# Patch embedding of a two-layer image tower: six input transfers, an earlier row table, and an accumulator split over two banks

**Profile.** One profiled execution on the slowest core, in us unless ns is written; L12 is line 12 of the kernel. 1 busy time (PEld: TensorE's weight loads), 2 busy tenths in 40 slices (PEclk: granted clock), 3 DMA queues, 4 the chain that ended last, 5 costly groups with the idle time before them and its releaser, 6 DMA issues.

```text
span 63.9 us, 1193 instructions; the slowest of 8 cores (62.8 to 63.9 us)
## 1 busy us (share of the span) xinstructions
PE 55.1 (86%) x455; PEld 45.7 (71%) x455; DVE 27.6 (43%) x94; ACT 20.2 (32%) x58; POOL 14.4 (23%) x40
## 2 busy tenths in 40 slices
PE   4986089899999799999999999999999999999300
PEld 3653046597996676969859769999998998988000
DVE  1000001939969934248579762689415011000540
ACT  2500000244869973212508323902611011031000
POOL 6910007339507960121203100300000000000020
PEclk9999999999999999999999999999999999999975
DMA  0699999999889999999840000000000000000001
GB/s 0 146 288 158 217 338 339 318 316 296 272 295 308 359 369 297 374 302 318 268 155 31 5 0 0 0 0 10 0 0 0 0 0 0 0 0 0 0 0 51
DMA packets 2549, 9.32 MB, mean 146 GB/s; under 512 B 452, under 2 KB 880, under 8 KB 1776
## 3 DMA queue, kind: packets, MB, share of 16 engines
q1 hardware_dynamic: 2480, 9.19, 46.7%
q10 hardware_dynamic: 64, 0.06, 0.3%
HBM read 9.17 MB, written 0.08 MB: 145 GB/s over the span
## 4 chain that ended last, share of the span: by engine, by line
issue 33%; PE 33%; DVE 14%; DMA 11%; POOL 2%; ACT 1%; POOLq 1%; SPq 1%; DVEq 0%; ACTq 0%
DMA embed_sb<-in_embed 11%; PE psum L307 7%; PE psum L298 5%; PE psum L338 3%; PE psum L463 3%; DVE prodv L821 3%; PE psum L316 2%; POOL rstd L1002 2%; DVE prod L800 2%; DVE psum L802 2%; PE psum L358 2%; PE psum L323 1%; PE psum L505 1%; PE psum L472 1%; DVE on L912 1%
## 5 line engine op out<-in xcount | busy, mean ns | idle before, releaser
L580 PE MATMUL psum<-wide,w_sb 128*128 128x128 f32 x112 | 13.5, 275 | 0.0
L580 PEld LDWEIGHTS psum<-wide,w_sb 128*128 128x128 f32 x112 | 13.3, 192 | 0.3
L1002 POOL TENSOR_TENSOR rstd<-var,expo 76x1 f32<-76x1 f32 (+2 forms) x5 | 3.0, 605 | 31.8 <-DVE var L976 19.4
L298 PE MATMUL psum<-still 128*128 128x256 bf16 x55 | 8.9, 308 | 0.9 <-POOL still L1004 0.9
L298 PEld LDWEIGHTS psum<-still 128*128 128x128 bf16 x55 | 5.8, 112 | 2.4 <-POOL still L1004 0.9
L338 PE MATMUL psum<-embed_sb 128*76 128x256 f32 x12 | 3.3, 394 | 2.5 <-DMA embed_sb<-in_embed 2.5
L768 DVE BATCH_NORM_STATS2 stats<-psum 76x6 f32<-76x256 f32 x1 | 0.4, 428 | 9.9 <-PE psum L338 9.9
L598 PE MATMUL psum<-wo_sb,wide 128*76 128x256 f32 x16 | 4.4, 387 | 0.0
L338 PEld LDWEIGHTS psum<-embed_sb 128*76 128x76 f32 x12 | 1.5, 146 | 4.0 <-DMA embed_sb<-in_embed 3.3
L951 DVE TENSOR_TENSOR up_b<-psum,b_tok 128x76 f32<-128x76 f32 x5 | 1.2, 238 | 6.4 <-PE psum L580 6.0
L727 ACT ACTIVATE wide<-up_b 128x76 f32<-128x76 f32 x6 | 1.5, 264 | 7.0 <-DVE up_b L951 7.0
(11 more groups left out here) (192 smaller groups left out, 97.0 us busy)
## 6 DMA issues: line engine op xcount, KB each, us to landing
w_sb<-in_w SPq DMA_DIRECT2D x4, 1024.0 KB, 20.6
wl_sb<-in_wl SPq DMA_DIRECT2D x1, 1024.0 KB, 12.5
wo_sb<-in_wo SPq DMA_DIRECT2D x1, 1024.0 KB, 16.6
embed_sb<-in_embed SPq DMA_DIRECT2D x3, 332.0 KB, 7.0
wqkv_sb<-in_wqkv SPq DMA_DIRECT2D x3, 256.0 KB, 8.5
w_sb<-in_w SPq DMA_DIRECT2D x1, 640.0 KB, 10.5
const_sb<-in_const SPq DMA_DIRECT2D x1, 217.5 KB, 7.8
out<-y SPq DMA_DIRECT2D x1, 80.0 KB, 1.7
```

The lines of the kernel that those rows point to most:

```text
L298: mm(o, still[:, :].to_broadcast([P, P]), still[:, :].to_broadcast([P, WARM]), start=not started, stop=not started, skip_group_check=True)
L580: last = mm(o, w1_sb[:, f, c * NX + e, :], xm[:, e, c, :], start=(e == 0 and c == 0), stop=(f < FB and e == NX - 1 and c == EC - 1))
L1002: return tt(dst, x, exponents, ALU.pow)
```

**Starting point.**

| what | us |
|---|---|
| median of 3 runs | 65.68 (65.38 to 68.37) |
| the profiled execution, its own time | 65.72 |
| its span on the slowest core (core 5) | 63.9 |
| spans of the eight cores | 62.8 to 63.9 |

**Task.**

```
proj = einsum('bnd,ed->bne', patches, W) + b        # 768 pixels of a patch -> 256
h = concat([cls, proj], axis=1) + pos_embed
h = concat([cls_tok, h], axis=1)                    # 38 tokens an image, 76 a core
h = h + attn0(layernorm(h))                         # q, k, v from one layer norm
h = h + ffn0(layernorm(h)); h = h + attn1(layernorm(h)); h = h + moe1(layernorm(h))
```

**Modification.**

`embed` is loaded in six transfers of one chunk each instead of three of two. The row table's product follows the second chunk instead of the fourth. The accumulator is two tiles of 128 columns in two banks (1 and 2) instead of one of 256, so each chunk has a product for each half, and the two halves end with a signal each. VectorE takes the statistics of each half as its signal comes, and one aggregation joins them.

```diff
--- before.py
+++ after.py
@@ -51,8 +51,8 @@
 BP = 3
 FB = 6
 BR = BP * NX * FC
-TOK_LOADS = 3
-ROWS_AFTER = 3
+TOK_LOADS = (0, 1, 2, 3, 4, 5, 6)
+ROWS_AFTER = 1
 ROWS = 48
 LAMBDA_INIT = 0.8 - 0.6 * math.exp(-0.3 * 12)
 RMS_EPS, LN_EPS, LN_EPS_OUT = 1e-8, 1e-5, 1e-12
@@ -132,7 +132,7 @@
         hT = wide[:, (5 + NX) * EC:, :]
 
 
-        stats0 = sb("stats0", [P, 6])
+        stats0 = sb("stats0", [P, EC, 6])
         mean0 = sb("mean0", [P, 2])
         neg_mean0 = sb("neg_mean0", [P, 1])
         var0 = sb("var0", [P, 2])
@@ -218,7 +218,7 @@
 
         d_rows, d_const, d_w0, d_l1, d_small, d_b1, d_wo2, d_gamma, d_out = (
             sem(n) for n in ("d_rows", "d_const", "d_w0", "d_l1", "d_small", "d_b1", "d_wo2", "d_gamma", "d_out"))
-        d_embed = [sem(f"d_embed{i}") for i in range(TOK_LOADS)]
+        d_embed = [sem(f"d_embed{i}") for i in range(len(TOK_LOADS) - 1)]
         d_qkv = [sem(f"d_qkv{i}") for i in range(3)]
         d_w1 = [sem(f"d_w1_{i}") for i in range(FC // 2)]
 
@@ -238,6 +238,7 @@
         ev = {n: sem(n) for n in names}
 
 
+        h0 = [psum[0:T, 1 + j, 0:P] for j in range(EC)]
         s0 = psum[0:T, 5:7, 0:H0 * H0]
         query0, key0 = bank[0][0:T, 0:P], bank[3][0:T, 0:P]
         query1, key1 = bank[1][0:T, 0:P], bank[4][0:T, 0:P]
@@ -260,8 +261,8 @@
 
         @block.sync
         def _(sp):
-            for i in range(TOK_LOADS):
-                c = slice(i * PC // TOK_LOADS, (i + 1) * PC // TOK_LOADS)
+            for i in range(len(TOK_LOADS) - 1):
+                c = slice(TOK_LOADS[i], TOK_LOADS[i + 1])
                 sp.dma_start(embed_sb[:, c], embed[:, c]).then_inc(d_embed[i], 16)
             sp.dma_start(const_sb[:], const).then_inc(d_const, 16)
             for i in range(3):
@@ -331,15 +332,17 @@
 
             wait("still_ready")
             keep_warm(20, started=False)
-            o = bank[2][0:T, 0:E]
             for c in range(PC):
-                if c % (PC // TOK_LOADS) == 0:
-                    pe.wait_ge(d_embed[c * TOK_LOADS // PC], 16)
-                last = mm(o, patches_sb[:, c, :], tok_w_sb[:, c, :], start=(c == 0), stop=(c == PC - 1))
+                if c in TOK_LOADS:
+                    pe.wait_ge(d_embed[TOK_LOADS.index(c)], 16)
+                for j in range(EC):
+                    last = mm(h0[j], patches_sb[:, c, :], tok_w_sb[:, c, j * P:(j + 1) * P], start=(c == 0), stop=(c == PC - 1))
+                    if c == PC - 1:
+                        last.then_inc(ev["proj_done"], 1)
                 if c == ROWS_AFTER:
                     pe.wait_ge(d_rows, 16)
-                    mm(o, sel_sb[:, :], rows_sb[:, :], start=False, stop=False)
-            last.then_inc(ev["proj_done"], 1)
+                    for j in range(EC):
+                        mm(h0[j], sel_sb[:, :], rows_sb[:, j * P:(j + 1) * P], start=False, stop=False)
 
             keep_warm(10, started=False)
             pe.wait_ge(d_const, 16)
@@ -763,13 +766,14 @@
             nc.vector.memset(mean_col[:, :], 1.0 / E).then_inc(ev["ones_ready"], 1)
 
 
-            wait("proj_done")
-            h0 = bank[2][0:T, 0:E]
-            step(nc.vector.bn_stats(stats0[0:T, :], h0))
-            step(nc.vector.bn_aggr(mean0[0:T, :], stats0[0:T, :]))
+            for j in range(EC):
+                wait("proj_done", j + 1)
+                last = nc.vector.bn_stats(stats0[0:T, j, :], h0[j])
+            step(last)
+            step(nc.vector.bn_aggr(mean0[0:T, :], stats0[0:T, :, :].rearrange("p j s -> p (j s)")))
             for c in range(EC):
                 f = slice(c * P, (c + 1) * P)
-                ts(hc0[0:T, f], h0[:, f], mean0[0:T, 0:1], None, ALU.subtract).then_inc(ev["hc0_ready"], 1)
+                ts(hc0[0:T, f], h0[c], mean0[0:T, 0:1], None, ALU.subtract).then_inc(ev["hc0_ready"], 1)
             ts(var0[0:T, 0:1], mean0[0:T, 1:2], LN_EPS, None, ALU.add)
             ts(var0[0:T, 1:2], mean0[0:T, 1:2], LN_EPS, 1.0 / SCALE0, ALU.add, ALU.mult).then_inc(ev["var0_ready"], 1)
             ts(neg_mean0[0:T, :], mean0[0:T, 0:1], -1.0, None, ALU.mult).then_inc(ev["mean0_ready"], 1)
```

**Outcome.** New time over old: 1.0154, so slower.

With the change the kernel takes 66.63 us (median of 5, 66.35 to 67.43) where the kernel before took 65.74 us beside it: 1.0154 times the time, 95% interval 1.0102 to 1.0205. It is slower, by about 0.9 us. Ratios here compare executions in which no die was disturbed; two of the experiments' profiles (three transfers of short rows, and two issuing engines) fell into disturbed ones, so from those I read only the transfers.

What follows compares the result with a forecast made beforehand. The table's arrival was taken to bound the kernel until 8.2 us; sums would end 1.1 to 1.3 us earlier, but w0 limits the slowest core's gain to 0.3 us: 65.2 us from 65.68, between 64.5 and 66.1.

Steps and rivals of the forecast that it cites:

- I expect the last landing to stay near 9.0 us.: Embedding table's transfers: bytes and their order stay, so the last should land near 9.0 us, as before.
- One chunk, or one and a half, is left behind the last landing.: TensorE's products after the table's last byte: about one chunk (0.55 us) to one and a half, instead of almost 2 us.
- the expected gain of 1.1 to 1.3 us at the sums: End of TensorE's products over the table: near 9.6 to 9.8 us instead of 10.9, 1.1 to 1.3 us earlier.
- Two products of half the columns are neutral.: TensorE's product of each chunk: splitting it into two of half the columns was taken to cost nothing.
- Statistics in halves gain 0.1 us.: Statistics behind the table's sums: taking them in halves was counted as 0.1 us gained.
- The exponential is held by w0 on some cores, which caps the gain.: ScalarE's exponential of the scores follows w0's centring: at most 0.7 us gained on core 5, nothing on core 7.
- The strongest way to the other side.: Six issues hold SyncE about 1.3 us longer; constants and w0 landing 1.5 us later give 67.1 us; slower by over 2%: 0.08.

**Why the prediction was wrong.**

The main cause of the 0.9 us is that the last chunk of the table lands later. Six transfers instead of three moved its landing from 8.97 to 10.19 us in the mean of the eight cores; the work behind it, up to the end of the aggregation that joins the statistics, shrank only from 2.00 to 1.38 us. The difference, 0.60 us, reaches the end, because from the mix of the attention maps on both kernels take 44.7 us. The mean core's span grew by 0.64 us, the slowest core's by more: its spans are 64.6 to 65.2 us in the executions compared, and 63.6 to 64.2 before. The last landings spread wider, from 9.4 to 10.7 us over the cores where it was 8.5 to 9.5.

- *"I expect the last landing to stay near 9.0 us."* This is the step that failed. I took bytes and order for what sets the landing. The number of transfers sets it too: with the change's products kept, three transfers landed the last pair at 9.25 us, six at 10.19, and six with the old row length at 10.01. Three transfers of rows half as long landed it at 9.43. With the three old transfers put back, the kernel took 1.0008 times the time before (0.998 to 1.004); with the six transfers as the only change, 1.029 (1.020 to 1.039).
- *One chunk, or one and a half, is left behind the last landing.* Right: the statistics start 0.61 us behind it, against 1.36. But the expected gain of 1.1 to 1.3 us at the sums was too large even with the landing fixed: the "almost 2 us" of products behind the last landing were read from core 5, and the mean of the eight cores was 1.36; some 0.6 us could be gained (an estimate: from the last landing to the end of the aggregation it was 2.00 us before, 1.38 after). With the change on three transfers the aggregation ended at 10.93 us, 0.04 earlier than before, since the last pair landed at 9.25 us with both its chunks to do.
- *Two products of half the columns are neutral.* Right at full clock: eight matmuls take 1.10 us where four took 1.09.
- *Statistics in halves gain 0.1 us.* Right: on core 5 the aggregation ends 0.57 us behind the last product, where it was 0.68. Counted from the first statistics to the aggregation's start it looks longer, 0.55 us against 0.46, but only because the first half's statistics now begin before the second half is summed.
- *The exponential is held by w0 on some cores, which caps the gain.* So it stood before, but after the change the exponential waited for the table's chain on seven of the eight cores, so there was no gain to cap.
- *The strongest way to the other side.* Its direction was right, its path was not. I put the delay of six issues on the constants and w0; w0's centring on ScalarE started 0.4 us later in the mean (15.21 to 15.60 us), which the exponential felt on one core at most. The delay hit the table itself.
- *What was not in the sum at all: the clock.* On one core of the profiled execution the granted clock was at its lower level, 1.2 GHz, from about 9.4 to 12.8 us, behind a 1.51 us wait for a chunk, which cost some 1.1 us there, and the kernel's time is its slowest core's. Why this wait and not one of 1.98 us on another core is not shown, and such a core is not the six transfers' alone: with the change on three transfers, two of ten executions had a core at a mean clock of 0.97. The dip is not the main cause: in three of the four executions compared after the change the slowest core's mean clock was 0.98 or more, and with idle products in the waits the kernel still took 1.0107 times the time before (1.0068 to 1.0146).

What stays open is how the number of transfers delays the last one. The Trainium skill, page "DMA: Bandwidth & Descriptors", section "Rules for kernel authors", advises one transfer in place of two over halves of the partitions, since both share the same DMA engines. This case agrees: six transfers over half of the partitions each, in place of three over all, landed the table 0.76 us later. Whether it is the pace of one issuing engine or a cost for each transfer was not settled: with two engines issuing, the sixth was issued at 2.1 us instead of 3.1 and still landed at 11.15, but it then ran beside other loads. Between 4 and 8 us, in the mean of the cores, the DMA engines were busy 0.95 of the time and moved 197 GB/s before, 0.84 and 175 GB/s after the change; that looks like engines left without work rather than slower ones, but three transfers of half-length rows also show 0.86, so it settles nothing. What the shorter rows cost is open too: in three transfers they landed at 9.43 us, but that kernel took 1.031 times the time before (1.021 to 1.041).

**What to carry to other kernels.**

Cutting a load finer pays only if the last piece lands later by less than the work behind it shrinks; read the landing of the last transfer, issue and latency, and not only the work behind it. Here the pieces gave back 0.62 us of the work behind it and took 1.22 us of landing. And when an operation is split in halves, compare up to the end of what needs both. Ask, too, of every new wait whether an engine's clock falls behind it, because the slowest of eight cores sets the time.

**What the runs showed of the hardware.**

- Three transfers of 332 KB landed the table at 8.97 us, six of 166 KB at 10.19, with eight cores loading at once. In the profiles of four other kernels it was 9.25 with three, and 10.01 to 10.03 with six. Between 4 and 8 us a core moved 176 to 214 GB/s with three and 154 to 210 with six.
- On one core a single wait of 1.51 us was followed by the clock's lower level from about 9.4 to 12.8 us; in the same execution waits of 1.24, 1.50 and 1.98 us on three other cores were not, and before the change neither was one of 2.27 us.
- Issuing the six transfers from two engines made the last one land 1 us later (11.15 us), though it was issued 1 us earlier.
